# Choosing mixing matrices with one-hot matmuls, and the order of the first tile's products

### Which function is being tuned?

```python
W = weights[condition]
y = jnp.einsum('bct,bcd->bdt', x, W)

def _binary_diff_weight(w, base):
    d = w - base
    coeff = jnp.mean(jnp.abs(d))
    return base + coeff * jnp.sign(d)

gate = jnp.einsum('bsh,ih->bsi', y, W1)
up = jnp.einsum('bsh,ih->bsi', y, W3)
out = x + jnp.einsum('bsi,hi->bsh', silu(gate) * up, W2)
```

### What does the change do?

The candidates are loaded on 16 partitions, one for each candidate, and rearranged by both engines. A comparison makes a one-hot row for every batch row (`chosen`), and eight matmuls multiply the candidates by it into one PSUM bank. Sixteen small copies place the blocks. The 26 warm-up matmuls become 5 ahead of the choice and 6 behind it. The load of `x` is in four parts. In the first tile the products with y's high part come first in each half, those with its low part last. Some work of ScalarE and VectorE in the first 40 us stands in another order: the mean of the gate comes ahead of the second tile's sign products, `t_add(0)` behind the last absorb, `absorb(0)` and `signs(0)` later.

```diff
-    WARM_UP = 26
+    WARM_UP = 5
+    WARM_AGAIN = 6
...
-            sp.dma_start(itok[:], cond).then_inc(itok_in, 16)
-            sp.dma_start(choices, cond_w).then_inc(choices_in, 16)
+            sp.dma_start(choices, cond_w[0:C, :, :].rearrange("c s d -> s c d")).then_inc(choices_in, 16)
...
+            nc.gpsimd.iota(own[:], pattern=[[0, PER_GROUP], [0, GROUPS]], base=0, channel_multiplier=1)\
+              .then_inc(own_ready, 1)
...
+        def place(b, a):
+            src = psum[a * C:(a + 1) * C, PICK_BANK, 0:C * GROUPS]\
+                .rearrange("p (j b g) -> p b g j", j=SHARE, b=PER_GROUP)[:, b, :, :]
+            first = b * C + a * SHARE
+            return mix_diag[b * C:(b + 1) * C, :, first:first + SHARE], src
+
+        def part_of(share):
+            js = slice(share * SHARE // 2, (share + 1) * SHARE // 2)
+            return by_part[:, js, :, :], choices.rearrange("p c (a j) -> p j a c", a=PER_GROUP)[:, js, :, :]
...
+            def pick():
+                pe.wait_ge(chosen_ready, 1)
+                n = PER_GROUP * GROUPS
+                for j in range(SHARE):
+                    if j == 0:
+                        pe.wait_ge(parted_act, 1)
+                    elif j == SHARE // 2:
+                        pe.wait_ge(parted_dve, 1)
+                    last = nc.tensor.matmul(psum[:, PICK_BANK, j * n:(j + 1) * n],
+                                            by_part[:, j, :, :].rearrange("p a c -> p (a c)"),
+                                            chosen[:].rearrange("p b g -> p (b g)"), start=True, stop=True)
+                last.then_inc(picked, 1)
+
+            warm_up(WARM_UP)
+            pick()
+            warm_up(WARM_AGAIN)
             for g in range(GROUPS):
-                pe.wait_ge(even_placed, (g // HG + 1) * PER_GROUP // 2)
-                pe.wait_ge(odd_placed, (g // HG + 1) * PER_GROUP // 2)
-                pe.wait_ge(x_loaded[g // HG], 16)
+                if g == 0:
+                    pe.wait_ge(placed_act, PLACED)
+                    pe.wait_ge(placed_dve, PLACED)
+                pe.wait_ge(x_loaded[g // 2], 16)
...
             def early_base(u):
                 pe.wait_ge(early_low_ready, u + 1)
                 for half in range(2):
+                    pe.wait_ge(y_high_ready, (half + 1) * HG)
+                    pe.wait_ge(y_copied, 1 if u == 0 else 3)
+                    dst = psum[:, BASE_BANKS[u] + half, :]
+                    for k in range(KT):
+                        n = slice(u * UNIT + k * P, u * UNIT + (k + 1) * P)
+                        b = half * KT + k
+                        nc.tensor.matmul(dst, w_high[:, 0, n], y_high[:, b, :], start=(k == 0), stop=False)
+                        nc.tensor.matmul(dst, w_low[:, 0, n], y_high[:, b, :], start=False, stop=False)
                     pe.wait_ge(y_low_ready, (half + 1) * HG)
-                    pe.wait_ge(y_copied, 1 if u == 0 else 3)
-                    whole(psum[:, BASE_BANKS[u] + half, :], 0, u * UNIT, half).then_inc(early_base_summed, 1)
+                    for k in range(KT):
+                        n = slice(u * UNIT + k * P, u * UNIT + (k + 1) * P)
+                        last = nc.tensor.matmul(dst, w_high[:, 0, n], y_low[:, half * KT + k, :], start=False,
+                                                stop=(k == KT - 1))
+                    last.then_inc(early_base_summed, 1)
...
             def early_sign(u):
...
+                        if half == 0:
+                            mean(gate, CHUNKS)
                         pe.wait_ge(early_base_read, half + 1)
-                        if half == 1:
-                            mean(gate, CHUNKS)
...
-            split_itok()
-            dve.wait_ge(bits_ready, 2 * BITS - 1)
+            dve.wait_ge(own_ready, 1)
+            dve.wait_ge(index_in, 16)
+            nc.vector.tensor_tensor(chosen[:], index[:], own[:], ALU.is_equal).then_inc(chosen_ready, 1)
+            dve.wait_ge(choices_in, 16)
+            dst, src = part_of(1)
+            nc.vector.tensor_copy(dst, src).then_inc(parted_dve, 1)
             dve.wait_ge(diag_zeroed, 1)
-            for half in range(2):
-                pick_mix(half)
+            dve.wait_ge(picked, 1)
+            for a in range(PER_GROUP // 2, PER_GROUP):
+                for b in range(PER_GROUP):
+                    dst, src = place(b, a)
+                    nc.vector.tensor_copy(dst, src).then_inc(placed_dve, 1)
...
-                if c == 4:
-                    t_add(0)
-
-
-            absorb(0)
+
+            t_add(0)
+
             coefficient(gate, CHUNKS)
```

More of the change, by code:

```diff
@@ L25, in adaln_ffn @@
     CANDIDATES = cond_w.shape[1]
-    BITS = CANDIDATES.bit_length() - 1
     PER_GROUP = P // C
@@ L36, in adaln_ffn @@
     H_SLOTS = 4
-    WARM_UP = 26
+    WARM_UP = 5
+    WARM_AGAIN = 6
     assert UNIT == HIDDEN == HALF == 512 and TILES % 2 == 0 and PER_GROUP * C == P
-    assert CANDIDATES == 1 << BITS and KT == 4
+    assert PER_GROUP * C == P and C % PER_GROUP == 0 and KT == 4
     gate, up, down = 0, 1, 2
@@ L88, in adaln_ffn @@
         warm = sb("warm", [P, 1], F32)
-        itok = sb("itok", [P, GROUPS], I32)
-        bit = sb("bit", [P, BITS, GROUPS], I32)
-        rest = sb("rest", [P, BITS, GROUPS], I32)
+        index = sb("index", [CANDIDATES, PER_GROUP, GROUPS], I32)
+        own = sb("own", [CANDIDATES, PER_GROUP, GROUPS], I32)
+        chosen = sb("chosen", [CANDIDATES, PER_GROUP, GROUPS], F32)
         at = 0
@@ L99, in adaln_ffn @@
         at += GROUPS * P
-        choices = hidden[:, at:at + CANDIDATES * C].rearrange("p (s d) -> p s d", s=CANDIDATES)
+        choices = hidden[0:CANDIDATES, at:at + C * C].rearrange("p (c d) -> p c d", c=C)
         T_AT = at
+        at += C * C
+        SHARE = C // PER_GROUP
+        by_part = hidden[0:CANDIDATES, at:at + C * C].rearrange("p (j a c) -> p j a c", j=SHARE, a=PER_GROUP)
+        at += C * C
         w1_diff = hidden[:, TILES * (TOKENS - UNIT):]
[L103 to L108, removed]
+        assert T_AT + 3 * PAIR <= TILES * (TOKENS - UNIT) + 2 * PAIR and at <= TILES * (TOKENS - UNIT)
         early_sign_of = [buf[:].rearrange("p s n -> p (s n)")[:, 0:UNIT] for buf in (plain_w_high, plain_w_low)]
@@ L123, in adaln_ffn @@
         MEAN_BANK = 7
+        PICK_BANK = 6
         STEP_BANKS = [4, 2]
@@ L132, in adaln_ffn @@
         OUT_BANKS = [LAST[2], LAST[2] + 1, LAST_C[1], LAST[1], LAST[1] + 1, LAST_C[0], LAST[0], LAST[0] + 1]
-        itok_in = sem("itok_in")
+        index_in = sem("index_in")
         choices_in = sem("choices_in")
+        parted_act = sem("parted_act")
+        parted_dve = sem("parted_dve")
+        own_ready = sem("own_ready")
+        chosen_ready = sem("chosen_ready")
+        picked = sem("picked")
         diag_zeroed = sem("diag_zeroed")
-        x_loaded = [sem(f"x_loaded{i}") for i in range(2)]
+        x_loaded = [sem(f"x_loaded{i}") for i in range(4)]
+        m1_first_in = sem("m1_first_in")
         w1_in = [sem(f"w1_in{c}") for c in range(CHUNKS)]
@@ L143, in adaln_ffn @@
         out_done = sem("out_done")
[L144 to L148, removed]
+        placed_act = sem("placed_act")
+        placed_dve = sem("placed_dve")
         const_ready = sem("const_ready")
@@ L267, in plain_parts @@
             return buf[0][:, q % 2, :]
+        PLACED = PER_GROUP * PER_GROUP // 2
+        def place(b, a):
[6 more added lines that the diff above has]
+            return by_part[:, js, :, :], choices.rearrange("p c (a j) -> p j a c", a=PER_GROUP)[:, js, :, :]
         HIGH, LOW = (w_high, plain_w_high), (w_low, plain_w_low)
@@ L274, in _ @@
         def _(sp):
-            sp.dma_start(itok[:], cond).then_inc(itok_in, 16)
-            sp.dma_start(choices, cond_w).then_inc(choices_in, 16)
+            sp.dma_start(choices, cond_w[0:C, :, :].rearrange("c s d -> s c d")).then_inc(choices_in, 16)
             x_dram = x.rearrange("(g b) c t -> (b c) g t", g=GROUPS)
-            for i in range(2):
-                g = slice(i * HG, (i + 1) * HG)
+            for i in range(4):
+                g = slice(2 * i, 2 * i + 2)
                 sp.dma_start(x_in[:, g, :], x_dram[:, g, :]).then_inc(x_loaded[i], 16)
@@ L284, in _ @@
                 s = chunk(c)
-                sp.dma_start(ring[:, s], m1_flat[:, s]).then_inc(w1_in[c], 16)
+                sp.dma_start(ring[:, s], m1_flat[:, s]).then_inc(m1_first_in if c == 0 else w1_in[c], 16)
                 sp.dma_start(w1_diff[:, s], w1_flat[:, s]).then_inc(w1_in[c], 16)
@@ L349, in _, with warm_up @@
             pe.wait_ge(const_ready, 1)
-            for _ in range(WARM_UP):
-                nc.tensor.matmul(psum[:, MEAN_BANK, 0:P], mean_of[:], mean_of[:], start=True, stop=True)
+            def warm_up(count):
+                for _ in range(count):
+                    nc.tensor.matmul(psum[:, MEAN_BANK, 0:P], mean_of[:], mean_of[:], start=True, stop=True)
+            def pick():
[13 more added lines that the diff above has]
```

(68 more changed lines are left out.)

### What does the profiler show before the change?

One profiled execution on the slowest core, in us unless ns is written; L12 is line 12 of the kernel. 1 busy time (PEld: TensorE's weight loads), 2 busy tenths in 40 slices (PEclk: granted clock), 3 DMA queues, 4 the chain that ended last, 5 costly groups with the idle time before them and its releaser, 6 DMA issues.

```text
span 242.2 us, 2926 instructions
## 1 busy us (share of the span) xinstructions
PE 237.7 (98%) x1096; PEld 198.6 (82%) x1096; DVE 177.3 (73%) x214; ACT 135.7 (56%) x188; POOL 1.2 (0%) x5
## 2 busy tenths in 40 slices
PE   8999999999999999999999999999999999999994
PEld 8988888888888788888888888888888888888883
DVE  3989969989889789799999995796863452523053
ACT  5199978698999969985565641541423131322000
POOL 1000000000000000000000000000000000000000
PEclk9999999999999999999999999999999999999999
DMA  6999900467279846636522202020220660000044
GB/s 188 407 410 407 352 16 5 173 190 263 84 279 348 330 165 200 206 121 246 168 97 87 88 0 89 8 78 0 87 89 0 195 239 3 0 0 0 0 176 173
DMA packets 12190, 36.11 MB, mean 149 GB/s; under 512 B 1296, under 2 KB 1808, under 8 KB 12176
## 3 DMA queue, kind: packets, MB, share of 16 engines
q1 hardware_dynamic: 12176, 35.92, 42.2%
HBM read 33.82 MB, written 2.10 MB: 148 GB/s over the span
## 4 chain that ended last, share of the span: by engine, by line
PE 92%; DVE 3%; ACT 3%; DMA 1%; issue 0%; SPq 0%; DVEq 0%
PE psum L450 15%; PE psum L454 14%; PE psum L452 14%; PE psum L545 10%; PE psum L546 10%; PE psum L544 10%; PE psum L383 3%; PE psum L385 3%; PE psum L384 3%; DVE scratch L1061 2%; PE psum L410 2%; PE psum L430 2%; PE psum L411 2%; PE psum L431 2%; PE psum L432 2%; ACT y_high L616 1%
## 5 line engine op out<-in xcount | busy, mean ns | idle before, releaser
L544 PE MATMUL psum<-w_high,y_high 128*128 128x512 f32 x112 | 43.6, 389 | 0.0
L545 PE MATMUL psum<-w_low,y_high 128*128 128x512 f32 x112 | 43.6, 389 | 0.0
L546 PE MATMUL psum<-w_high,y_low 128*128 128x512 f32 x112 | 43.6, 389 | 0.0
L1030 DVE TENSOR_TENSOR y_low<-hidden,y_high 128x1024 fp32r<-128x1024 f32 x14 | 17.0, 1223 | 25.5 <-ACT y_high L740 25.3
L450 PE MATMUL psum<-y_high,w_high 128*128 128x512 f32 x88 | 34.4, 391 | 0.0
L740 ACT CAST y_high<-hidden 128x1024 fp32r<-128x1024 f32 x14 | 14.7, 1055 | 35.0 <-PE psum L546 35.0
L452 PE MATMUL psum<-y_low,w_high 128*128 128x512 f32 x88 | 34.3, 390 | 0.0
L454 PE MATMUL psum<-y_high,w_low 128*128 128x512 f32 x88 | 34.2, 389 | 0.0
L450 PE MATMUL psum<-y_high,plain_w_high 128*128 128x512 f32 x66 | 25.8, 391 | 0.0
L454 PE MATMUL psum<-y_high,plain_w_low 128*128 128x512 f32 x66 | 25.7, 389 | 0.0
L452 PE MATMUL psum<-y_low,plain_w_high 128*128 128x512 f32 x66 | 25.7, 389 | 0.0
(11 more groups left out here) (99 smaller groups left out, 412.0 us busy)
## 6 DMA issues: line engine op xcount, KB each, us to landing
ring<-in_m SPq DMA_DIRECT2D x34, 512.0 KB, 4.6
ring<-in_w SPq DMA_DIRECT2D x9, 512.0 KB, 3.8
hidden<-in_w SPq DMA_DIRECT2D x6, 512.0 KB, 13.3
scratch<-in_w SPq DMA_DIRECT2D x5, 512.0 KB, 3.7
hidden<-in_x SPq DMA_DIRECT2D x2, 1024.0 KB, 7.0
scratch<-in_x SPq DMA_DIRECT2D x1, 2048.0 KB, 9.8
out<-scratch SPq DMA_DIRECT2D x8, 256.0 KB, 2.0
hidden<-in_cond_w SPq DMA_DIRECT2D x1, 256.0 KB, 2.8
```

The lines of the kernel that those rows point to most:

```text
L544: nc.tensor.matmul(dst, h_high, w_high[:, w_set, m], start=start, stop=False)
L545: nc.tensor.matmul(dst, h_high, w_low[:, w_set, m], start=False, stop=False)
L546: return nc.tensor.matmul(dst, h_low, w_high[:, w_set, m], start=False, stop=stop)
L1030: nc.vector.tensor_tensor(h_part(y_low, u), hidden_of(u).rearrange("p (h t) -> p h t", h=2), h_part(y_high, u).bitcast(F32), ALU.subtract)\
```

### How long did it take before?

| what | value |
|---|---|
| median of three runs | 243.98 us (243.91 to 244.13) |
| the profiled execution | 243.93 us, span 242.2 us |
| TensorE matmul | 237.7 us busy (98%), x1096 |
| VectorE | 177.3 us busy (73%), x214 |
| ScalarE | 135.7 us busy (56%), x188 |
| GpSimd | 1.2 us busy (0%), x5 |
| chain that ended last | PE 92%, DVE 3%, ACT 3%, DMA 1% |
| DMA | 12190 packets, 36.11 MB, mean 149 GB/s |

### What happened to the run time?

The edit cost 0.68% of the run time.

| | before | changed |
|---|---|---|
| median | 244.01 us (243.91 to 244.13, 4 runs) | 245.78 us (245.31 to 246.01, 4 runs) |
| profiled execution, span | 243.93 us, 242.2 us | 245.65 us, 243.8 us |
| first product of the tiles starts | 16.93 us | 18.71 us |
| TensorE's rate rises | 6.13 us | 12.86 us |

The changed kernel is slower: ratio 1.0068, 95% interval 1.0056 to 1.008. Of the 1.77 us between the medians, 1.78 us are there when the first product of the tiles starts; behind it both kernels need the same time (243.93 - 16.93 = 227.00 us, 245.65 - 18.71 = 226.94 us).

A forecast was written before the change was run, and what follows sets the result against it. TensorE was taken as the limit only from 16.93 us on. The first product 2.2 us earlier, less 0.4 for weaker warm-up and 0.1 for the mean, gave 1.7 us saved: 242.3 us, between 241.3 and 243.5 us.

The forecast's parts named there:

- From 16.93 us on, what is saved ahead is saved at the end: From the tiles' first product on: TensorE is busy almost without a gap, so a microsecond saved earlier shortens the whole kernel.
- Picked by 5.2 us, placed by 7.4 us: Ahead of the mixing: candidates parted by 4.0 us, picked by 5.2, sixteen small placements on two engines done by 7.4.
- TensorE is warmed less, 0.4 us: At the mixing's start: with the shorter, broken warm-up it may begin at the slow rate, priced as 0.4 us lost.
- the pauses keep TensorE slow through the mixing: Rival, mixing into first tile: 64 matmuls take 9.1 us instead of 7.31, ending near 244.8 us; chance of slower 0.07.
- The first product follows the mixing at once: Between mixing and tiles: the first product no longer waits for ScalarE and starts at 14.7 us; no separate size given.
- the whole way from 16.93 to 14.7 us: Start of the tiles' first product: earlier placing and no wait for ScalarE bring it forward, a gain of 2.2 us.
- The mean costs 0.1 us: At the mean of the gate's differences: TensorE arrives about 29 us, when ScalarE's last sum ends, losing 0.1 us.

### Why was the prediction wrong?

The change made the kernel slower by 1.77 us (245.78 against 244.01 us, ratio 1.0068); forecast was 242.3 us, 1.7 us faster, with 241.3 to 243.5 us as the range.

**The main cause.** TensorE ran at half its rate until 12.86 us, where in the kernel before it had come to the full rate at 6.13 us (there the starts of its records close up from 0.213 to 0.112 us): with 5 warm-up matmuls, an idle stretch of 0.74 us and 8 choosing matmuls of 16 rows in place of 26 warm-up matmuls in a row. At the half rate the choice took 3.59 us, and the mixing 8.42 instead of 7.31 us. Two runs show it from both sides. With 12 warm-up matmuls instead of 5 and nothing else changed, the choice took 1.97 us, the mixing 7.38 us, and the kernel 244.59 us, 1.2 us less, with more work ahead of the choice. And the kernel before, its choice by VectorE untouched, took 245.93 us once its warm-up was cut to 5 matmuls.

**"From 16.93 us on, what is saved ahead is saved at the end": right.** The time from the first product to the end was 227.00 us before and 226.94 us after; in the runs of the twelve warm-up matmuls and of the new order alone it was 226.96 and 226.99 us. The whole outcome is decided by when the tiles begin.

**"Picked by 5.2 us, placed by 7.4 us": the step that failed first.** The candidates were parted at 4.15 us, near the 4.0 forecast, and the placing took 2.01 us, near the 2.2 forecast. The choice between them was put at 1.2 us and took 3.59 us. Two things were missed: the rate was the slow one, and a record of 32 columns was not cheaper than one of 128. Start to start both stood 0.213 us apart; with the choosing matmuls widened to 128 columns the choice took 3.75 us. At the fast rate it was still 1.97 us. (The old choice's predicated copies took 2.9 us per half by VectorE's rows, not 2.7; nothing rests on it.)

**"TensorE is warmed less, 0.4 us": the right mechanism, and the term that was mis-sized most.** The mixing alone took 1.11 us longer, and the choice lost some 1.6 us more (3.59 against 1.97 us). The prediction charged the slow rate to the mixing only, while the choice and the six warm-up matmuls behind it lie on the same path: these were slow as well (2.93 against 1.60 us) and held the mixing back by 0.54 us after the last block had been placed at 9.99 us. An estimate from these rows is 1.62 + 0.54 + 1.11 = 3.27 us in place of 0.4: at the full rate from the choice on, the kernel would have taken about 245.65 - 3.27 = 242.4 us. The shortest execution with seven warm-up matmuls instead of five took 242.58 us. So the slow rate accounts for most of the 3.5 us between the forecast and the measured time; of the rest, the choice began 0.29 us later than forecast and at the full rate would have taken 0.77 us longer.

The price stood beside counts of instructions in windows of a microsecond, 7 against 11, with no working that leads from them to 0.4 us. Those counts (of the sixth and the eighth microsecond, not the fifth and seventh) include records that overlap an edge, and the spacings show nearly a factor of two. By them the slow mixing of the prediction's rival, 64 records, would take 13.7 us and not 9.1.

**The rival "the pauses keep TensorE slow through the mixing": the slow rate came, but ended sooner, and without pauses too.** It ended 2.33 us into the mixing. And the pauses are not needed for it: with seven warm-up matmuls, which leave TensorE no idle stretch, 4 of 10 executions took 246.15 to 246.42 us, and in the one of them that was profiled the rate rose only at 13.97 us. The chance of 0.07 for a slower kernel was too low, for nothing in the trace bore out an early rise once the unbroken row of warm-up matmuls was gone.

The Trainium skill, "TensorE: Matmul & The Clock Gate", Part 1, says the array stands at 1.2 GHz by default and is released to 2.4 GHz by activity. The traces agree: in each the spacing of the records falls once, from 0.213 to 0.112 us. The same part of the Trainium skill says that the moment differs by half a microsecond from run to run. Here the same kernel with seven warm-up matmuls took 242.58 to 243.61 us in six executions and 246.15 to 246.42 us in four, which is more than that spread would give, and the measurement decides. By that page of the Trainium skill alone the 26 warm-up matmuls were work with a purpose, not a filler.

**"The first product follows the mixing at once": right, and worth 0.49 us.** The order alone, in the kernel before, gave 243.36 us (ratio 0.9978, 0.9967 to 0.9989), in two groups: five executions at 243.19 to 243.36 us, four at 243.92 to 243.96 us. The 0.49 us is read from profiled executions, in the changed kernel and in one of the five. It was outweighed. The prediction had booked the whole way from 16.93 to 14.7 us as one gain and did not ask for this part's own price.

**"The mean costs 0.1 us": not seen.** ScalarE's last sum was ready at 32.38 us and TensorE came to it at 33.34 us. In the run with twelve warm-up matmuls instead of five both came about 1.35 us earlier (31.03 and 31.98 us), so the sums kept ahead. With the new order alone in the kernel before, the last sum (VectorE's, 30.75 us) was 0.17 us ahead of TensorE (30.92 us); whether the sums would be in time at the forecast pace is not shown.

**What stays open.** Why the rate rises so late. With seven warm-up matmuls and no idle stretch, 4 of 10 executions took over 246 us; with the choosing matmuls widened to 128 columns as well, 7 of 10 took 245.8 us or more; with their rows filled up to 128 too, none of 10, at 243.82 us. So filling the rows took the longer group away. What decides within one kernel which group an execution falls into is not settled, nor whether the idle stretch of the changed kernel adds to it, as its four executions all took 245.31 us or more. Only one execution of each kernel was profiled, so the moment of the rise in the others is inferred from their times. How far the choice could gain with TensorE fast from its first record stays an estimate: in the run with twelve warm-up matmuls the mixing still began at 10.21 us, 0.84 us behind the kernel before, since the choice had to wait for the warm-up.

### What carries over to other kernels?

Warm-up matmuls are part of the schedule: before they are cut or broken up, find in the trace when the spacing of TensorE's records halves, and charge everything on TensorE's path ahead of that moment at double. Work moved onto TensorE at the start of a kernel runs at its worst rate there (in all eight profiles TensorE was slow up to 5.48 us at least), and here a matmul of few columns was no cheaper than a full one, its weights having 128 columns all the same. When a change bundles a new method with a new order, price each apart; here the order gave back 0.49 us, and the new choice with its shorter warm-up cost 2.27 us (1.16 + 1.11).

### What did the runs show of the hardware?

- The granted-clock column read 1.00 while records stood 0.213 us apart and while they stood 0.112 us apart. In all eight traces the record of the granted clock begins within 0.06 us of the first closely spaced record, and the column reads 1.00 ahead of it too; the spacing tells the level.
- The rate rose at 6.13 and 5.84 us behind unbroken warm-up matmuls (26 of them), at 5.48 us with 12, and at 12.86 us (5 warm-up matmuls and the choice), 13.97 and 13.68 us (7 and the choice, 32 and 128 columns), 7.05 us (7 and the choice with filled rows) and 14.58 us (5, then idle until the mixing).
- Choosing records of 16 rows and 32 columns stood 0.213 us apart in the slow stretch and 0.113 us apart in the fast one, as records of 128 columns do.
- One binary came out at 242.58 to 243.61 us and at 246.15 to 246.42 us on one chip in the same series, while the kernel before took 243.79 to 244.62 us in 29 of its thirty runs; the thirtieth took 300.69 us at a mean granted clock of 0.754.
